# Causal mask of the maxima added by VectorE, and the expert matrices prepared in the last batch

## The edit

The mask matmul, its identity and the two-block mask are dropped. The mask is one row of 512 columns per partition, zero but for the last 128, and the maximum is a `tensor_tensor_reduce`, which adds the mask to the scores in place in PSUM and accumulates the maximum into one column; the two 256-wide maxima of the fifth step, one instruction before, are two. The sign is changed where the maxima are split.

Loading the expert matrices and their split, the selection matrix `picks` and the first chunk's input become items of the last batch, in other buffers (`turned`, `xt`, `kvn`). What is left of the last batch behind its last `pv` is no longer done ahead of the chunks, but one item after each hidden block of the first chunk and of those behind it; a third scratch bank (PSUM bank 6) serves it.

```diff
+    s, c = SB * (B - 1), B - 1
+    put(s - 5, "load_matrices", c)
+    put(s + 3, "picks", c)
+    put(s + 6, "matrices_high", c)
+    put(s + 8, "matrices_low", c)
+    put(s + 10, "picks_high", c)
+    put(s + 12, "first_split", c)
...
+TAIL = AFTER[1:6] + [None] + AFTER[6:] + AFTER_ROUTES
...
+def left_over(c, n):
+    return [item for item in TAIL[HB * c + n:HB * c + n + 1] if item]
...
# VectorE, "max"
-                        if k == PS - 1:
-                            a = dve.tensor_reduce(nm[:, g % 2, 1, 2 * (u % 2):2 * (u % 2) + 2],
-                                                  psum[:, MAX_BANKS[(SB * c + m) % 3], :].rearrange("p (a c) -> p a c", a=2), AX.X, ALU.max, negate=True)
-                        else:
-                            for i, qt, c0 in MAX_STEPS[k]:
-                                h = 2 * (u % 2) + i
-                                a = dve.tensor_reduce(nm[:, g % 2, qt, h:h + 1], psum[:, MAX_BANKS[(SB * c + m) % 3], c0:c0 + (qt + 1) * P],
-                                                      AX.X, ALU.max, negate=True)
+                        for i, qt, c0 in MAX_STEPS[k]:
+                            h, w = 2 * (u % 2) + i, (qt + 1) * P
+                            scores = psum[:, MAX_BANKS[(SB * c + m) % 3], c0:c0 + w]
+                            a = dve.tensor_tensor_reduce(out=scores, in0=scores, in1=maskb[:, T - w:], scale=1.0, scalar=LEAST,
+                                                         op0=ALU.add, op1=ALU.max, accum_out=nm[:, g % 2, qt, h:h + 1])
...
# TensorE, "max"
-                                      ks[0:STACK_ROWS, s, 0:w], start=n == 0, stop=False)
...
-                        pe.matmul(diagonal, identb[:, :], maskb[:, 0:diagonal.shape[1], :], start=False, stop=True).then_inc(s_mx, 1)
+                                          ks[0:STACK_ROWS, s, 0:w], start=True, stop=True)
+                        a.then_inc(s_mx, 1)
...
# TensorE, end of a hidden block, and what stands ahead of the chunks
+                        attend(left_over(c, n))
...
-            attend(AFTER)
-
-            pe.wait_ge(s_on, GROUPS * B)
+            attend(AFTER[:1])
```

More of the change, by code:

```diff
@@ L26 @@
 TAKEN = 3e38
+LEAST = -3e38
 MAX_STEPS = (((0, 3, 0),), ((0, 2, 0), (0, 0, 384)), ((1, 3, 0),), ((1, 2, 0), (1, 0, 384)),
@@ L137 @@
 DOUBLES = ("rope", "contents")
-SCRATCH_BANKS = (2, 3)
+SCRATCH_BANKS = (2, 3, 6)
 def scratch_table():
-    table, made, doubles, last, age = {}, [0, 0], 0, [None, None], [0, 0]
+    table, made, doubles, last, age = {}, [0, 0, 0], 0, [None, None, None], [0, 0]
     for t, item in enumerate(MAIN + AFTER):
         if item[0] in SINGLES:
-            n = 0 if age[0] <= age[1] else 1
+            n = 2 if t >= len(MAIN) else 0 if age[0] <= age[1] else 1
             made[n] += 1
             table[item] = (n, made[n], last[n])
-            last[n], age[n] = ("single", n, made[n]), t
+            last[n] = ("single", n, made[n])
+            if n < 2:
+                age[n] = t
         elif item[0] in DOUBLES:
             doubles += 1
-            table[item] = (doubles, tuple(last))
-            last, age = [("double", doubles)] * 2, [t, t]
+            table[item] = (doubles, tuple(last[:2]))
+            last, age = [("double", doubles)] * 2 + last[2:], [t, t]
     return table, made, doubles
@@ L163 @@
 HB = FH // P
-ROUTING_AT = 1
 ROUTED = FE // P
@@ L192 @@
 CHUNK_ORDER = [block for kind, _, block in CHUNK_ITEMS if kind == "hidden"]
-def last_routing(c, n):
-    at = HB * c + n - ROUTING_AT
-    return AFTER_ROUTES[at:at + 1] if at >= 0 else []
+TAIL = AFTER[1:6] + [None] + AFTER[6:] + AFTER_ROUTES
+assert AFTER[0] == ("pv", B - 1, GROUPS - 1, 0)
+def left_over(c, n):
+    return [item for item in TAIL[HB * c + n:HB * c + n + 1] if item]
 def count_of(c):
@@ L250, in mla_moe_kernel @@
         ident = sb("ident", [P, P])
-        identb = sb("identb", [P, P], bf16)
-        maskb = sb("maskb", [P, 2, P], bf16)
+        maskb = sb("maskb", [P, T], bf16)
         lower = sb("lower", [P, NG, NG])
@@ L299, in mla_moe_kernel @@
         above = sb("above", [P, NT, NG * NG])
-        equal = sb("equal", [P, NT, NG * NG])
+        equal = chosen8[:, :, 0:NG * NG]
         rank = sbias
@@ L323, in mla_moe_kernel @@
         s_const = sem("constants_made")
-        CONSTS = 5
+        CONSTS = 4
         s_ones = sem("stack_ones_made")
@@ L327, in mla_moe_kernel @@
         s_xr = sem("residual_loaded")
-        s_made = [sem(f"scratch{k}_made") for k in range(2)]
-        s_read = [sem(f"scratch{k}_read") for k in range(2)]
+        s_made = [sem(f"scratch{k}_made") for k in range(3)]
+        s_read = [sem(f"scratch{k}_read") for k in range(3)]
         s_made2 = sem("both_scratch_made")
@@ L380, in mla_moe_kernel @@
         yt = [view(T) for _ in range(2)]
-        picks = view(FE)[0:E, :]
+        picks = xt[0:E, 0:FE]
         arena, taken = probs[:, 0, :, :].rearrange("p s t -> p (s t)"), [0]
-        w_in = view(3 * T).rearrange("p (n d) -> p n d", n=3)
         xd = [view(NT * C).rearrange("p (n d) -> p n d", n=NT) for _ in range(2)]
-        xdt = [view(T) for _ in range(2)]
-        cwd = [view(NT * E).rearrange("p (n e) -> p n e", n=NT) for _ in range(2)]
+        flat = turned[:, :, :, :].rearrange("p a b t -> p (a b t)")
+        w_in = flat[:, 0:3 * T].rearrange("p (n d) -> p n d", n=3)
+        xdt = [flat[:, 3 * T:], view(T)]
+        cwd = [kvn[:, :, :].rearrange("p n d -> p (n d)")[:, 0:NT * E].rearrange("p (n e) -> p n e", n=NT),
+               view(NT * E).rearrange("p (n e) -> p n e", n=NT)]
         zd = [turned[:, i, 0, :].rearrange("p (n d) -> p n d", n=NT) for i in range(2)]
@@ L486, in attend @@
                                                      tile[i * RD:i * RD + RD, use % 2, :, :].bitcast(f32)).then_inc(s_mv[use % 2], 16)
+                    elif kind == "load_matrices":
+                        after(sp, s_lo, pair_number(c, NB - 1) + 1)
+                        for dst, src in ((w_in[:, 0, :], gate), (w_in[:, 1, :], up), (w_in[:, 2, 0:HS], sgate), (w_in[:, 2, HS:], sup)):
+                            sp.dma_start(dst, src).then_inc(s_we, 16)
+                        sp.wait_ge(s_keptt, 16)
+                        sp.wait_ge(s_keptw, 16)
+                        after(sp, s_kvl, c + 1)
+                        sp.dma_start(xdt[0], x1t_dram[0]).then_inc(s_dxt[0], 16)
+                        sp.dma_start(cwd[0].rearrange("p n e -> p (n e)"), cw_dram[0]).then_inc(s_dxt[0], 16)
                     elif kind == "turn_x1":
@@ L510, in _ @@
             sp.wait_ge(s_pv, GROUPS * B - 1)
-            for dst, src in ((w_in[:, 0, :], gate), (w_in[:, 1, :], up), (w_in[:, 2, 0:HS], sgate), (w_in[:, 2, HS:], sup)):
-                sp.dma_start(dst, src).then_inc(s_we, 16)
             sp.wait_ge(s_kept, 16 * (B - 1))
@@ L517, in chunk @@
             def chunk(c, q):
-                if within(c, -1, B - 1):
+                if within(c, 0, B - 1):
                     after(sp, s_u, HB * c)
@@ L529, in chunk @@
                     sp.dma_start(out[c - 2].rearrange("(n p) d -> p n d", p=P), yd[q]).then_inc(s_out[q], 16)
-            chunk(-1, 1)
+            chunk(0, 0)
+            sp.wait_ge(s_pv, GROUPS * B)
+            for dst, src, n in ((wdn[:, 0:FE], down, ROUTED), (wdn[:, FE:], sdown, HB - ROUTED)):
+                sp.dma_start(dst.rearrange("p (k c) -> p k c", c=C), src.rearrange("(k p) c -> p k c", p=P)).then_inc(s_wd, 16)
             attend(AFTER)
@@ L534, in _ @@
             sp.wait_ge(s_keptt, 16 * B)
[L535 to L538, removed]
             chunk(1, 1)
@@ L550, in _ @@
             pool.memset(ident[:, :], 0.0).then_inc(s_zero, 1)
-            pool.memset(identb[:, :], 0.0).then_inc(s_zero, 1)
-            pool.memset(maskb[:, :, :], 0.0).then_inc(s_zero, 1)
+            pool.memset(maskb[:, :], 0.0).then_inc(s_zero, 1)
             pool.memset(lower[:, :, :], 0.0).then_inc(s_zero, 1)
             pool.memset(mhalf[:, :], -0.5).then_inc(s_const, 1)
[L555 to L560, removed]
+            pool.wait_ge(s_zero, 3)
+            pool.affine_select(out=ident[:, :], in_=ident[:, :], compare_op=ALU.not_equal, fill=1.0, base=0,
+                               pattern=[[-1, P]], channel_multiplier=1).then_inc(s_const, 1)
+            pool.affine_select(out=maskb[:, T - P:], in_=maskb[:, T - P:], compare_op=ALU.is_ge, fill=HIDDEN, base=0,
+                               pattern=[[-1, P]], channel_multiplier=1).then_inc(s_const, 1)
             pool.affine_select(out=lower[:, :, :], in_=lower[:, :, :], compare_op=ALU.is_ge, fill=1.0, base=0,
                                pattern=[[-1, NG], [1, NG]], channel_multiplier=0).then_inc(s_zero, 1)
-            pool.wait_ge(s_zero, 5)
+            pool.wait_ge(s_zero, 4)
             pool.memset(ks[ROPE_ROWS:P, :, :].bitcast(f32), 1.0).then_inc(s_ones, 1)
@@ L593, in attend @@
                                                channel_multiplier=-1).then_inc(s_msk, 1)
```

(64 more changed lines are left out.)

## The computation

```python
# attention: 16 heads, 8 content + 32 rotary dimensions, causal
scores = einsum('bhqd,bhkd->bhqk', q, k) * scale
scores = where(tril, scores, -inf)
out = einsum('bhqk,bhkd->bhqd', softmax(scores), v) @ W_o
x = layernorm(x + out)
# experts: 16 routed (32 wide, 4 chosen within 2 of 4 groups) and one shared (256 wide)
h = silu(gate(x)) * up(x)
x = layernorm(x + down(h * combine) + shared_down(h_shared))
```

## Baseline

| | before |
|---|---|
| time, median of 3 runs | 1318.04 us |
| time of the profiled execution | 1306.79 us |
| span of the profiled execution | 1305.1 us |
| PE (TensorE matmul) busy | 1163.6 us, 89% |
| DVE (VectorE) busy | 1015.5 us, 78% |
| ACT (ScalarE) busy | 708.8 us, 54% |
| POOL (GpSimd) busy | 707.4 us, 54% |
| the chain of waits that ended last | PE 55%, DVE 24%, POOL 5%, ACT 4% |
| the mask matmul (L1135) in that chain | 2% |
| the exponential (L702) | 640 of 595 ns |

### Profiler output for the unedited kernel

One profiled execution on the slowest core, in us unless ns is written; L12 is line 12 of the kernel. 1 busy time (PEld: TensorE's weight loads), 2 busy tenths in 40 slices (PEclk: granted clock), 3 DMA queues, 4 the chain that ended last, 5 costly groups with the idle time before them and its releaser, 6 DMA issues.

```text
span 1305.1 us, 23121 instructions
## 1 busy us (share of the span) xinstructions
PE 1163.6 (89%) x7608; PEld 833.0 (64%) x7608; DVE 1015.5 (78%) x2649; ACT 708.8 (54%) x1249; POOL 707.4 (54%) x882
## 2 busy tenths in 40 slices
PE   3578999999899999999989999999999659999996
PEld 2256676666666666666666666666666347887885
DVE  5277789888888889898888888798878366777776
ACT  2125665656555555666555665556656435555553
POOL 4435555555546455555545565555553236677674
PEclk9789999999999999999999999999999869999999
DMA  2768777786777686777867776868761111122111
GB/s 62 161 174 177 181 165 194 168 195 182 158 185 166 168 186 181 175 187 165 194 160 192 186 154 179 189 175 180 183 157 48 51 55 44 51 59 68 51 51 49
DMA packets 111943, 186.17 MB, mean 143 GB/s; under 512 B 24432, under 2 KB 66768, under 8 KB 108752
## 3 DMA queue, kind: packets, MB, share of 16 engines
q1 hardware_dynamic: 106192, 158.47, 50.3%
q10 hardware_dynamic: 5632, 26.22, 8.0%
HBM read 44.63 MB, written 38.27 MB: 64 GB/s over the span
## 4 chain that ended last, share of the span: by engine, by line
PE 55%; DVE 24%; POOL 5%; ACT 4%; SPq 4%; issue 4%; DMA 3%; ACTq 0%; DVEq 0%; POOLq 0%
PE psum L1170 8%; PE psum L1131 6%; PE psum L1153 6%; DVE turned L864 6%; PE psum L1114 5%; DVE nm L883 5%; PE psum L1110 4%; SPq L485 3%; PE psum L1206 3%; PE psum L1208 3%; PE psum L1207 3%; DMA qs<-low 3%; PE psum L1135 2%; DVE nm L878 2%; POOL probs L591 2%
## 5 line engine op out<-in xcount | busy, mean ns | idle before, releaser
L702 ACT ACTIVATE probs<-psum 128x512 f32<-128x512 f32 x640 | 374.0, 595 | 242.8 <-PE psum L1153 171.0
L883 DVE TENSOR_REDUCE nm<-psum 128x1 f32<-128x512 f32 (+2 forms) x768 | 354.7, 505 | 51.7 <-PE psum L1135 50.0
L1153 PE MATMUL psum<-qs,ks 122*128 122x512 f32 (+3 forms) x1024 | 325.5, 379 | 8.2 <-ACT probs L702 7.8
L575 POOL TENSOR_TENSOR turned<-turned 128x512 f32<-128x512 f32 x128 | 163.4, 1276 | 294.3 <-DVE turned L864 294.0
L1131 PE MATMUL psum<-ks,qs 120*128 120x512 f32 (+3 forms) x1024 | 274.7, 331 | 39.2 <-DVE nm L883 22.4
L1131 PEld LDWEIGHTS psum<-ks,qs 120*128 120x128 f32 x1024 | 185.0, 193 | 72.7 <-DVE nm L883 30.5
L864 DVE TENSOR_TENSOR turned<-psum,table 128x1024 f32<-128x1024 f32 x128 | 156.6, 1223 | 74.9 <-PE psum L1114 28.5
L1153 PEld LDWEIGHTS psum<-qs,ks 122*128 122x128 f32 x1024 | 172.4, 194 | 50.2 <-issue 32.1
L580 POOL TENSOR_TENSOR low<-turned,high 128x1024 fp32r<-128x1024 f32 x64 | 151.7, 2370 | 91.2 <-ACT high L696 91.2
L591 POOL TENSOR_SCALAR_AFFINE_SELECT probs<-probs 128x256 f32<-128x256 f32 (+1 forms) x384 | 173.2, 482 | 0.0
L605 POOL TENSOR_TENSOR qs<-probs,ks 128x512 fp32r<-128x512 f32 x96 | 123.8, 1290 | 85.9 <-ACT ks L778 84.2
(11 more groups left out here) (170 smaller groups left out, 1830.2 us busy)
## 6 DMA issues: line engine op xcount, KB each, us to landing
ks<-high SPq DMA_DIRECT2D x256, 128.0 KB, 2.6
qs<-high SPq DMA_DIRECT2D x256, 128.0 KB, 3.3
content_rows<-high SPq DMA_DIRECT2D x64, 256.0 KB, 2.8
ks<-low SPq DMA_DIRECT2D x128, 128.0 KB, 4.9
qs<-low SPq DMA_DIRECT2D x128, 128.0 KB, 3.4
qs<-content_rows ACTq DMA_DIRECT2D x64, 192.0 KB
ks<-content_rows ACTq DMA_DIRECT2D x64, 192.0 KB
content_rows<-low SPq DMA_DIRECT2D x32, 256.0 KB, 3.3
```

Source lines behind the costliest of these rows:

```text
L575: pool.tensor_tensor(out=turned[:, k, 0, :], in0=turned[:, k, 0, :], in1=turned[:, k, 1, :], op=ALU.add).then_inc(s_rot, 1)
L702: act.activation(probs[:, (u // 2) % 2, PS * (u % 2) + k, :], psum[:, 4 + m % 2, :], ACT.Exp, scale=SCALE).then_inc(s_exp, 1)
L883: a = dve.tensor_reduce(nm[:, g % 2, qt, h:h + 1], psum[:, MAX_BANKS[(SB * c + m) % 3], c0:c0 + (qt + 1) * P], AX.X, ALU.max, negate=True)
L1153: a = pe.matmul(psum[:, 4 + m % 2, c0:c0 + w], ks[0:STACK_ROWS + 2, s, kt * P:kt * P + P], qs[0:STACK_ROWS + 2, s, kt * P:T], start=True, ...
```

## Forecast, written ahead of the run

The prediction took the fuller of TensorE and VectorE to set each batch, the bound moving from TensorE to VectorE. Terms: 1318 + 2 (batches) - 21 (end), about 1299 us; range 1276 to 1330.

## Measured

New time over old: 1.0116, so slower.

The changed kernel takes 1333.10 us (median of 4 runs, 1331.93 to 1334.42) where the kernel before takes 1318.42: a ratio of 1.0116, 95% interval 1.0099 to 1.0134. It is slower by 1.2%, which is clear of the interval but small. The profiled execution took 1332.98 us.

A forecast was written before the change was run, and what follows sets the result against it.

The forecast's parts named there:

- The mask matmul leaves TensorE, which then needs about 52 us of a batch instead of 56: Steady batches: 40 mask matmuls per batch leave TensorE, taking its busy time from 56.1 to about 52 us.
- the 4 us that were to come free: Steady batches: TensorE time per batch that dropping the mask matmul, 40 overlapping records of 285 ns, was to free.
- VectorE goes from 51.1 to 57.5 us of a batch: Steady batches: accumulated maxima and split double maxima raise VectorE from 51.1 to about 57.5 us of a 60 us batch.
- the two terms: VectorE per batch: 64 accumulated values at 0.08 us, 5.1 us; splitting eight double maxima into sixteen, 1.2 us.
- The bound changes engine and the batch stays near 60 us: Steady batches: VectorE becomes fuller than TensorE; each batch grows 0 to +0.3 us, up to +5 us over the batches.
- It ends slower if an accumulated value costs 0.15 us: VectorE maxima: over 62 us needed, batch grows some 3 us, 45 in all, about 1341 us; chance of slower 0.21.
- the case that was forecast: Steady batches: TensorE falls to about 52 us, VectorE rises to about 57.5, and the batch stays near 60 us.
- the rivals: Only one way to end slower was named: accumulated values costing VectorE 0.15 us, about 1341 us; chance of slower 0.21.
- The end gains 20 to 22 us net: End of attention: preparation during the last batch lets the first chunk start about 24 us earlier; net 20 to 22 us.
- The term of 4 us for the work that moved into the chunks: Expert chunks: some 4 us of the output chain's matmuls move into the chunk, reducing the 24 us earlier start.

The follow-up runs named there:

- the zero matmul in the maxima: Whole change plus a matmul of the mask's size adding zeros in every score step, against the kernel before: 1325.77 us, ratio 1.0046.

## Afterwards

### Why the prediction was wrong

The forecast was 1299 us, faster; the kernel took 1333.1, outside the range of 1276 to 1330. Main cause: without the mask matmul TensorE's clock falls to 1.2 GHz again and again in the attention (granted clock 0.95 instead of 1.00), and VectorE's longer maxima cost time beside it. Against the new end of the attention alone (0.9917 of the time before) the whole change (1.0116) loses 2.0%, some 26 us. A useless matmul in each score step, which brings the clock from 0.95 back to 0.99, recovers 1.0% (ratio 1.0017; it was timed on another chip, and each ratio is against the kernel before on the same chip). VectorE's part has no single size: between kernels that differ in its work alone it was 0.8% where TensorE had no such matmul, 1.3% where the matmul stood in the maxima and 0.3% where it stood elsewhere, the last of these within the noise.

*The mask matmul leaves TensorE, which then needs about 52 us of a batch instead of 56.* This step failed. It took the clock as given. TensorE was busy 56.3 us of a batch before and 56.3 us after, as the granted clock went from 1.00 to 0.95 in the steady stretch. By the two levels, 0.95 means that a tenth of the time ran at half speed, 60 of 600 us. That is about 6 us of a batch, for work that takes 3 at full speed: an estimate, and most of the 4 us that were to come free. With plain maxima and no mask on either engine, so with the matmul gone and nothing put on VectorE, the kernel was 1.2% slower than with the matmul (1324.75 against 1308.74 us, on the same chip). And the whole change became faster when TensorE did a useless matmul elsewhere (ratio 1.0017 instead of 1.0116).

What tips the clock is not shown. One fall came right behind a wait: TensorE stood for 2.03 us until VectorE's maxima were done, and then the clock was at 0.50 for the work behind. In the trace of before the longest such wait was 1.3 us, and the clock held. But windows of 2 us over the stretch from 300 to 900 us show 15 falls in the whole change, and only six of them come within 2 us of such a wait; three come with a wait of 1.9 to 2.4 us for a DMA, and six with one of 0.7 to 1.0 us for the exponential. Nor is a long wait enough: three of the waits of about 2 us for VectorE were followed by no fall, and the kernel before waited 2.0 us for a DMA with the clock at 1.00 throughout. These are its waits, and those for the DMA in the kernel after (us in total, times, longest):

```profile
PE psum L1131 <- DVE nm L883: 14.9, 13, 1.3
PE psum L1131 <- DMA qs<-low: 9.1, 8, 2.0
```

```profile
PE psum L1161 <- DMA qs<-low: 8.4, 5, 2.4
```

With no mask at all the longest wait for VectorE was 1.7 us, no longer than with the zero matmul in the maxima, yet the clock was 0.95 there and 0.99 here. What goes with the low clock in every run is that TensorE lacks the matmul. The Trainium skill, page "TensorE: Matmul & The Clock Gate", section "HAM oscillation — how this bites in real kernels", describes a kernel in which TensorE waits for a DMA in every round, loses the high clock each time and pays in the work that follows. This trace agrees in part: the clock falls again and again, to a mean of 0.95, but some of the waits before it are for VectorE or ScalarE, and not every long wait brings a fall. The useless matmuls had zeros as weights and data; whether useful work moved into those waits would do the same was not tried.

*VectorE goes from 51.1 to 57.5 us of a batch.* The direction was right, the size was not: 54.5 us. Of the two terms, the accumulated values were taken as 64 extra instructions of 0.08 us. They are extra instructions, and longer ones, 140 ns; but each starts together with the next operation (both at 593.17 and both at 593.41 us, as the timeline of the kernel after has it), and the batch pays for longer maxima instead: 705 ns for 512 columns where the plain one took 684, 328 where it took 281 for 128. How much of that is the accumulator and how much the mask as a second operand, no run separates. The Trainium skill, page "VectorE: DVE Perf Modes", section "Two Vector instructions with no wait between them", says that an operation which also writes out its accumulator is two instructions; the trace agrees, with 1024 reads beside 1024 maxima. By the shapes, the batch pays 16 x (21 + 20 + 47) ns for maxima of 512, 384 and 128 columns, and 16 x 457 - 8 x 683 ns for the split double ones: 3.3 us, more than half of it from the split.

*The bound changes engine and the batch stays near 60 us.* It grew to 62.2 us. With the new end alone it was 60.8 us, and with VectorE's extra work and the useless matmul, which holds the clock at 0.99, it was 60.6 (396 exponentials in 600 us). So where the clock held, the batch did stay near 60 us; but TensorE's freed time was then spent again, and the case that was forecast, less work at the full clock, was seen in no run. The profiles are too close together to size VectorE's part.

*It ends slower if an accumulated value costs 0.15 us: VectorE then needs over 62 us, and the time is about 1341 us.* By the forecast's own terms that sum is 61.9 us, and it did not come: the accumulator's read took 140 ns, but beside the next operation, and VectorE needed 54.5 us of the batch. That the measured time lies near this rival's is luck. The way in which it did end slower, the clock, was not among the rivals.

*The end gains 20 to 22 us net, as the experts start 24 us earlier and 4 us of matmuls move into them.* The first expert matmul did come 21.7 us sooner after the last exponential, but the stretch from there to the end grew from 250.3 to 260.8 us, and the end by itself gained only 0.8%, about 10 us. The term of 4 us for the work that moved into the chunks (one batch's experts each) was too small: it measured 10.5 us. The starts of the chunks' first matmuls lie 18.98, 15.91, 14.30 us apart before, and 13.94, 27.42, 17.90, 14.71 after: it is the second chunk that pays most, 27.42 instead of 15.91 us. Timeline of the kernel after in that chunk:

```profile
1086.91 1.11 DVE L956 TENSOR_SCALAR x<-xr,mv,rstd 128x128 f32<-128x128 f32 x4 [3.04 <-POOL rstd L631]
...
1088.17 0.63 PE L1219 MATMUL psum<-ident,x 128*128 128x128 f32 x4 [2.16 <-DVE x L956]
...
1092.32 1.04 PE L1224 MATMUL psum<-rw,x1t 128*128 128x16 f32 x8 [2.13 <-ACT x1t L775]
...
1093.44 1.28 ACT L779 ACT_TABLE_LOAD   x1 [0.26 <-PE psum L1224]
...
1095.06 0.76 PE L1273 MATMUL psum<-ks 128*128 128x512 f32 x1 [1.70 <-issue]
...
1099.32 1.28 ACT L801 ACT_TABLE_LOAD   x1 [4.36 <-PE psum L1236]
...
1111.12 1.01 PE L1245 MATMUL psum<-ident,kvn 128*16 128x128 f32 x4 [2.91 <-DVE probs L1035]
```

The layer norm and the logits of the last batch stand in TensorE's order between the blocks, so TensorE waits for them there (2.16 and 2.13 us). It stands another 1.70 us before 1095.06, for nothing that the profile shows, and 2.91 us for VectorE's product before the next chunk's first matmuls (1111.12), while VectorE does the routing of the last batch in between (L970 to L978, some 3.4 us): 8.9 us in all, where it waited 1.0 us in the second chunk before. The exponential of the logits makes ScalarE load its table and load the old one again, 1.28 us each, in the middle of the gates' activations; and from 1095.06 the matmuls run at the lower clock (0.76 us, then 0.63 each, and 0.40 again from 1100.6). What each of these would give back was not measured.

### What to carry to other kernels

Taking work off a TensorE that is nearly full can be slower than leaving it there, by 1.2% here: before counting the freed time as won, look at the granted clock, and give a fall of it a place among the rivals. Work put at the same time on the engine that TensorE waits for added to the loss. And work moved out of an idle gap into a dense stretch keeps its waits when it keeps its order: count its latency there, and not its busy time alone.

### What the hardware showed unexpectedly

A matmul that does nothing useful, 640 times, made the changed kernel 1.0% faster (from a ratio of 1.0116 to one of 1.0017, each against the kernel before) and brought the granted clock of the steady stretch from 0.95 to 0.99; a zero matrix as weights and as data was enough for that. The `tensor_tensor_reduce` with a mask in SBUF and scores in PSUM costs 21 ns more than a plain maximum over 512 columns (705 against 684) and 47 ns more over 128 (328 against 281); the read of its accumulator, 140 ns, is a record of its own, which starts together with the next operation of VectorE.
